# A new order of the last batch on every engine, with that batch's x added by an identity matmul

### Which function is being tuned?

```python
def reference(x, ctx, mask, Wq, bq, Wk, bk, Wv, bv, Wo, bo, gamma, beta, rs, router_w, down_w, up_w):
    # x (4, 512, 512), ctx (4, 64, 512); 16 heads of 32; 8 experts of 16, the best 2 are kept
    hs = layernorm(x)
    q, k, v = heads(hs @ Wq.T + bq), heads(ctx @ Wk.T + bk), heads(ctx @ Wv.T + bv)
    s = clip(where(mask, clip(q @ k.T / sqrt(32), -50, 50), -10000), -50, 50)
    delta = (softmax(s) @ v) @ Wo.T + bo
    x1 = x + layernorm(clip(rs, 0, 0.3) * delta) * gamma + beta
    n = layernorm(x1)
    w = softmax(n @ router_w.T)                  # (4, 512, 8)
    gate = w * top2_mask(w)
    a = silu(n @ down_w.T)                       # (4, 512, 8, 16)
    return x1 + (gate * a) @ up_w.T
```

### What was edited?

The last batch gets lists and programs of its own on four engines (`last_step`). They hold what the last step and the part behind it held, in another order, tile by tile instead of pair by pair: the second half of batch 2's up matmuls comes behind the last projection, between the down matmuls of batch 3. TensorE adds x1 itself: a matmul of the identity with the x tile in f32 opens each of the last four U banks, and the up matmuls accumulate on it. ScalarE and VectorE then copy two banks each into `up_out`, from where they are stored, each on a semaphore of its own; before, VectorE added all four banks to x. The programs of batches 0 to 2 keep their order (the `ahead` argument goes, since it was false only for the last batch). Left out of the diff are those lines, `cross`, `down`, which now take a list of tiles, and blank lines.

```diff
...
-R_LAST = ["S0", "S1", "S2", "S3", "q2", "q3", "S4", "S5", "S6", "S7", "W0", "W1", "U0", "U1", "W2", "W3", "U2", "U3"]
+R_LAST = ["S0", "S1", "S2", "S3", "q2", "q3", "S4", "S5", "S6", "S7", "W0", "W1", "U0", "W2", "U1", "W3", "U2", "U3", "U0+", "U1+", "U2+", "U3+"]
 T_STEP = ["n0", "n1", "h0", "h1", "h2", "h3", "n2", "n3", "c0", "c1", "a0", "c2", "c3", "a1"]
+T_LAST = ["n0", "n1", "n2", "n3", "c0", "c1", "a0", "c2", "c3", "a1", "n0+", "n1+", "n2+", "n3+", "a0+", "a1+"]
+V_LAST = ["f0", "v00", "f1", "v01", "v10", "v11", "v20", "f2", "f3", "v21", "v30", "v31", "f0+", "f1+", "f2+", "f3+"]
 V_STEP = ["f0", "f1", "v00", "v01", "v10", "v11", "v20", "v21", "f2", "f3", "v30", "v31"]
-def steps_of(order, first="", last=""):
+def steps_of(order, first, last):
-    parts[AFTER - 1] = [u for u in order if u[0] not in last]
+    parts[AFTER - 1] = last
-        self.all = [(part, u) for part in sorted(parts) for u in parts[part]]
+        self.all = [(part + u.count("+"), u.strip("+")) for part in sorted(parts) for u in parts[part]]
...
-    ring_r = Ring(4, {BEFORE: R_BEFORE, 0: R_FIRST, 1: R_STEP, 2: R_STEP, 3: R_LAST,
-                      AFTER: [f"U{t}" for t in range(NT)]}, apart="SU")
-    ring_t = Ring(2, {BEFORE: ["h0", "h1", "h2", "h3"], **steps_of(T_STEP, "na", "h"),
-                      AFTER: ["n0", "n1", "n2", "n3", "a0", "a1"]})
-    ring_v = Ring(2, {**steps_of(V_STEP, "f"), AFTER: ["f0", "f1", "f2", "f3"]})
+    ring_r = Ring(4, {BEFORE: R_BEFORE, 0: R_FIRST, 1: R_STEP, 2: R_STEP, 3: R_LAST}, apart="SU")
+    ring_t = Ring(2, {BEFORE: ["h0", "h1", "h2", "h3"], **steps_of(T_STEP, "na", T_LAST)})
+    ring_v = Ring(2, {**steps_of(V_STEP, "f", V_LAST)})
...
-            def store(bb, done):
-                for t in range(NT):
-                    sp.wait_ge(done, NT * bb + t + 1 if done is out_ok else t + 1)
-                    sp.dma_start(out_tiles[:, bass.ds(NT * bb + t, 1), :],
-                                 xs[:, bass.ds(NT * bb + t, 1), :]).then_inc(stored, 16)
-            for bb in range(B - 1):
-                store(bb, out_ok)
-            store(B - 1, last_ok)
+            for i in range(NT * (B - 1)):
+                sp.wait_ge(out_ok, i + 1)
+                sp.dma_start(out_tiles[:, bass.ds(i, 1), :], xs[:, bass.ds(i, 1), :]).then_inc(stored, 16)
+            for t in range(NT):
+                sp.wait_ge(last_ok[t], 1)
+                sp.dma_start(out_tiles[:, bass.ds(NT * (B - 1) + t, 1), :], up_out[:, bass.ds(t, 1), :]
+                             ).then_inc(stored, 16)
...
             def up(part, t):
                 if t % 2 == 0:
                     pe.wait_ge(t_free, ring_t.count(part, f"a{t // 2}"))
-                k = take(part, f"U{t}")
-                passes(ps_r[k][:, :], three(hidt_hi[:, t, :], hidt_lo[:, t, :], up_hi[:, :], up_lo[:, :])
-                       ).then_inc(u_full, 1)
-            def step(b, experts=True, ahead=True):
+                k = ring_r.bank(part, f"U{t}") if part == AFTER else take(part, f"U{t}")
+                passes(ps_r[k][:, :], three(hidt_hi[:, t, :], hidt_lo[:, t, :], up_hi[:, :], up_lo[:, :]),
+                       start=part != AFTER).then_inc(u_full, 1)
+            def x1_into(b, t):
+                k = take(AFTER, f"U{t}")
+                pe.wait_ge(x1_ok, NT * b + t + 1)
+                pe.matmul(ps_r[k][:, :], ident[:, :], xs[:, NT * b + t, :], start=True, stop=False)
+            def step(b, experts=True):
...
+            def last_step(b):
+                pe.wait_ge(kbd_ok, 4 * (b + 1))
+                pe.wait_ge(mm_free, ring_r.count(b - 1, "Q0"))
+                scores(b, 0)
+                pe.wait_ge(mm_free, ring_r.count(b - 1, "Q1"))
+                x1n_transpose(b, b - 1, 0)
+                scores(b, 1)
+                query(b, 2)
+                query(b, 3)
+                pe.wait_ge(mm_free, ring_r.count(b, "q2"))
+                scores(b, 2)
+                x1n_transpose(b, b - 1, 1)
+                down(b, (0,))
+                pe.wait_ge(mm_free, ring_r.count(b, "q3"))
+                scores(b, 3)
+                weigh(b, 0, 0)
+                x1n_transpose(b, b - 1, 2)
+                down(b, (1,))
+                weigh(b, 0, 1)
+                weigh(b, 1, 0)
+                weigh(b, 1, 1)
+                x1n_transpose(b, b - 1, 3)
+                att_transpose(b, 0)
+                weigh(b, 2, 0)
+                down(b, (2,))
+                down(b, (3,))
+                att_transpose(b, 1)
+                weigh(b, 2, 1)
+                project(b, 0)
+                hid_transpose(b, b - 1, 0)
+                weigh(b, 3, 0)
+                att_transpose(b, 2)
+                weigh(b, 3, 1)
+                project(b, 1)
+                up(b, 0)
+                att_transpose(b, 3)
+                project(b, 2)
+                up(b, 1)
+                hid_transpose(b, b - 1, 1)
+                project(b, 3)
+                x1n_transpose(AFTER, b, 0)
+                x1n_transpose(AFTER, b, 1)
+                down(AFTER, (0,))
+                up(b, 2)
+                down(AFTER, (1,))
+                x1n_transpose(AFTER, b, 2)
+                up(b, 3)
+                x1n_transpose(AFTER, b, 3)
+                down(AFTER, (2,))
+                x1_into(b, 0)
+                x1_into(b, 1)
+                hid_transpose(AFTER, b, 0)
+                down(AFTER, (3,))
+                up(AFTER, 0)
+                up(AFTER, 1)
+                x1_into(b, 2)
+                x1_into(b, 3)
+                hid_transpose(AFTER, b, 1)
+                up(AFTER, 2)
+                up(AFTER, 3)
             pe.wait_ge(ident_ok, 1)
             hs_transpose(BEFORE, 0, 0)
...
             for b in range(1, B - 1):
                 step(b)
-            step(B - 1, ahead=False)
-            x1n_transpose(AFTER, B - 1, 0)
-            x1n_transpose(AFTER, B - 1, 1)
-            down(AFTER, 0)
-            x1n_transpose(AFTER, B - 1, 2)
-            x1n_transpose(AFTER, B - 1, 3)
-            down(AFTER, 1)
-            hid_transpose(AFTER, B - 1, 0)
-            up(AFTER, 0)
-            up(AFTER, 1)
-            hid_transpose(AFTER, B - 1, 1)
-            up(AFTER, 2)
-            up(AFTER, 3)
+            last_step(B - 1)
         @block.scalar
         def _(act):
...
+            def finish(t):
+                act.wait_ge(u_full, ring_r.count(AFTER, f"U{t}"))
+                act.wait_ge(out_ok, NT * (B - 2) + t + 1)
+                act.copy(up_out[:, t, :], ps_r[ring_r.bank(AFTER, f"U{t}")][:, :]).then_inc(last_ok[t], 1)
+            def last_step(b):
+                exp_scores(b, 0)
+                x1_hi(b, 0)
+                exp_scores(b, 1)
+                query_hi(b, 2)
+                query_hi(b, 3)
+                exp_scores(b, 2)
+                x1_hi(b, 1)
+                cross(b, (0,))
+                x1_norm(b - 1, 2)
+                exp_scores(b, 3)
+                x1_hi(b, 2)
+                cross(b, (1,))
+                x1_norm(b - 1, 3)
+                hidden_tanh(b, 0)
+                x1_hi(b, 3)
+                att_hi(b, 0)
+                cross(b, (2,))
+                cross(b, (3,))
+                att_hi(b, 1)
+                exp_logits(b - 1, 0)
+                hid_hi(b, 0)
+                hidden_tanh(b, 1)
+                att_hi(b, 2)
+                x1_norm(b, 0)
+                take_up(b, b - 1, 0)
+                att_hi(b, 3)
+                exp_logits(b - 1, 1)
+                hid_hi(b, 1)
+                x1_hi(AFTER, 0)
+                x1_norm(b, 1)
+                x1_hi(AFTER, 1)
+                cross(AFTER, (0,))
+                take_up(b, b - 1, 1)
+                x1_norm(b, 2)
+                cross(AFTER, (1,))
+                x1_hi(AFTER, 2)
+                hidden_tanh(AFTER, 0)
+                exp_logits(b, 0)
+                x1_norm(b, 3)
+                x1_hi(AFTER, 3)
+                take_up(b, b - 1, 2)
+                cross(AFTER, (2,))
+                take_up(b, b - 1, 3)
+                hid_hi(AFTER, 0)
+                cross(AFTER, (3,))
+                hidden_tanh(AFTER, 1)
+                exp_logits(b, 1)
+                finish(0)
+                hid_hi(AFTER, 1)
+                finish(2)
...
             for b in range(1, B - 1):
                 step(b)
-            step(B - 1, ahead=False)
-            take_up(B - 1, B - 2, 2)
-            take_up(B - 1, B - 2, 3)
-            x1_hi(AFTER, 0)
-            x1_hi(AFTER, 1)
-            x1_norm(B - 1, 2)
-            x1_norm(B - 1, 3)
-            cross(AFTER, 0)
-            hidden_tanh(AFTER, 0)
-            exp_logits(B - 1, 0)
-            x1_hi(AFTER, 2)
-            x1_hi(AFTER, 3)
-            cross(AFTER, 1)
-            hid_hi(AFTER, 0)
-            hidden_tanh(AFTER, 1)
-            exp_logits(B - 1, 1)
-            hid_hi(AFTER, 1)
+            last_step(B - 1)
...
-            def router(part, bb, j):
```

(217 more changed lines are left out.)

2 lines of the change are left out of this document (1 added, 1 removed).

### Where does the old version spend its time?

One profiled execution on the slowest core, in us unless ns is written; L12 is line 12 of the kernel. 1 busy time (PEld: TensorE's weight loads), 2 busy tenths in 40 slices (PEclk: granted clock), 3 DMA queues, 4 the chain that ended last, 5 costly groups with the idle time before them and its releaser, 6 DMA issues.

```text
span 252.1 us, 3478 instructions
## 1 busy us (share of the span) xinstructions
PE 219.9 (87%) x1184; PEld 177.0 (70%) x1184; DVE 174.6 (69%) x414; ACT 111.5 (44%) x196; POOL 93.6 (37%) x160
## 2 busy tenths in 40 slices
PE   0399899799999999996999999999997899956483
PEld 0388574689886788984867889877777898835361
DVE  2666483759676797399777873987773829977654
ACT  2544764625117586433445864352543313250420
POOL 5840010299934334014853340155430001565100
PEclk9999999999999999999999999999996599985579
DMA  7899100523000000000220000001200000112004
GB/s 223 292 389 338 55 0 1 168 47 123 0 0 3 0 0 4 0 0 0 86 83 0 3 0 0 4 26 57 85 0 3 0 0 0 46 42 83 0 0 166
DMA packets 9316, 14.65 MB, mean 58 GB/s; under 512 B 1618, under 2 KB 2642, under 8 KB 9300
## 3 DMA queue, kind: packets, MB, share of 16 engines
q1 hardware_dynamic: 8704, 14.44, 16.5%
q10 hardware_dynamic: 596, 0.01, 0.1%
HBM read 10.25 MB, written 4.19 MB: 57 GB/s over the span
## 4 chain that ended last, share of the span: by engine, by line
PE 68%; DVE 12%; ACT 7%; issue 6%; DMA 4%; POOL 2%; SPq 1%; ACTq 0%; DVEq 0%
PE ps_r L335 40%; PE ps_v L414 9%; PE ps_t L359 7%; PE ps_r L402 5%; PE ps_v L445 4%; DMA wk<-wk_t 4%; DVE attt_lo L802 2%; ACT stage L614 2%; ACT wk L597 1%; DVE stage L846 1%; PE ps_v L448 1%; DVE xs L955 1%; DVE ln_st L792 1%; POOL n_rstd L1152 1%; ACT kbd L645 1%
## 5 line engine op out<-in xcount | busy, mean ns | idle before, releaser
L414 PE MATMUL ps_v<-vbd,stage 128*128 128x66 f32 x256 | 34.0, 288 | 2.2 <-DVE stage L846 1.5
L414 PEld LDWEIGHTS ps_v<-vbd,stage 128*128 128x128 f32 x256 | 32.9, 206 | 3.3 <-issue 1.8
L578 ACT CAST attt_hi<-ps_t 128x512 fp32r<-128x512 f32 x32 | 17.5, 589 | 26.5 <-PE ps_t L359 26.2
L335 PE MATMUL ps_r<-hst_hi,wq_hi 128*128 128x512 f32 x64 | 26.2, 410 | 0.0
L359 PE MATMUL ps_t<-ident,wk 128*128 128x128 f32 x128 | 20.8, 306 | 5.4 <-ACT wk L597 4.5
L335 PE MATMUL ps_r<-hst_hi,wq_lo 128*128 128x512 f32 x64 | 25.3, 395 | 0.0
L335 PE MATMUL ps_r<-wo_hi,attt_lo 128*128 128x512 f32 x64 | 25.3, 395 | 0.0
L335 PE MATMUL ps_r<-wo_hi,attt_hi 128*128 128x512 f32 x64 | 25.3, 395 | 0.0
L335 PE MATMUL ps_r<-wo_lo,attt_hi 128*128 128x512 f32 x64 | 25.2, 394 | 0.0
L335 PE MATMUL ps_r<-hst_lo,wq_hi 128*128 128x512 f32 x64 | 25.2, 394 | 0.0
L602 ACT ACTIVATE q_hi<-ps_r,bq_sb 128x512 fp32r<-128x512 f32 x16 | 11.0, 689 | 31.3 <-PE ps_r L335 31.3
(11 more groups left out here) (115 smaller groups left out, 487.7 us busy)
## 6 DMA issues: line engine op xcount, KB each, us to landing
out<-xs SPq DMA_DIRECT2D x16, 256.0 KB, 2.0
xs<-x SPq DMA_DIRECT2D x3, 1024.0 KB, 6.0
xs<-x SPq DMA_DIRECT2D x2, 512.0 KB, 4.3
wk<-wk_t SPq DMA_DIRECT2D x1, 1024.0 KB, 9.7
stage<-wq_t SPq DMA_DIRECT2D x1, 1024.0 KB, 11.9
xs<-wv_t SPq DMA_DIRECT2D x1, 1024.0 KB, 13.9
xs<-wo_t SPq DMA_DIRECT2D x1, 1024.0 KB, 15.9
stage<-ctx_t SPq DMA_DIRECT2D x1, 512.0 KB, 5.8
```

Of the source, the lines that this page charges most:

```text
L335: last = pe.matmul(dst, w, m, start=start and i == 0, stop=stop and i == n - 1)
L414: mmi = pe.matmul(ps_v[k][:, i * VW:(i + 1) * VW], probs[:, p, t * P:(t + 1) * P], vbd[:, b, p, :], start=True, stop=True)
L578: act.copy(dst, ps_t[ring_t.bank(part, use)][:, 0:c * P].rearrange("p (c n) -> p c n", c=c)).then_inc(done, 1)
```

### How long did it take before?

| what | value |
|---|---|
| time, median of 3 runs | 256.29 us (253.81 to 258.71) |
| profiled execution, own time | 253.81 us |
| span of its trace | 252.1 us |
| TensorE matmuls, busy | 219.9 us, 87% |
| VectorE busy | 174.6 us, 69% |
| ScalarE busy | 111.5 us, 44% |
| GpSimd busy | 93.6 us, 37% |
| granted TensorE clock, mean | 0.946 |

### Did it help?

The edit saved 3.8% of the run time.

| | median | lowest to highest | ratio to the kernel before |
|---|---|---|---|
| kernel before | 256.73 us | 252.37 to 258.71 | |
| changed kernel | 243.32 us | 242.35 to 245.79 | 0.9615, 95% interval 0.9558 to 0.9673 |
| changed kernel, on another chip | 243.77 us | 242.31 to 244.87 | 0.9482, interval 0.9432 to 0.9532 |

The kernel is faster by some 4 to 5%. The runs of the kernel before scatter by 6 us (in its later runs the mean granted clock went from 0.946 near 254 us down to some 0.92 near 258.5 us), and the ratios leave out runs over 1.5% above the fastest, which is why they show less than the medians. The traces compared here are of 253.81 us (span 252.1) and 243.28 us (span 240.4): 11.7 us of span.

What follows compares the result with a forecast made beforehand. The prediction took one chain through all engines, going by pairs of tiles, to bound the end of the kernel, TensorE most of the rest. Gains of 9.4 us less 2 left 7.4 off 256.3: 248.9 us, between 244.0 and 254.0.

Steps and rivals of the forecast that it cites:

- the holes near 190 us: In the last batch near 190 us, where the clock is 0.57: filling TensorE's holes may give 1 us more.
- two up groups that leave the stretch before W3: Before the last projection W3: two up groups, six matmuls, leave that stretch, for 1.4 us.
- the last tile's x1n comes 4 us sooner: Behind W3: with tiles 0 and 1 earlier and 2 and 3 one by one, tile 3's x1n comes about 4 us sooner.
- 1.5 us for down work in the gap: Behind W3: halves of the down work fill the gap before tile 3's x1n instead of following it, another 1.5 us.
- 1.5 us for the finish: At the end: VectorE's two additions go behind the last low part, the last two run on two engines; 1.5 us together.
- About 2 us given back: Last batch: 2 us taken off for identity matmuls in idle time, GpSimd's additions beside VectorE's residuals, and more engine crossings.
- The rival of the prediction: Early last batch: new waits keep TensorE at half clock, projections slip 8 us or more, about 258 us; slower had 0.07.

### Why was the prediction right in its direction and too small?

The forecast was 248.9 us between 244.0 and 254.0, faster with 0.72; measured were 243.3 us, 0.7 us below that range (the ratio of 0.9615, taken of the 256.3 us that the forecast started from, gives 246.4, inside it). The direction and the place were right; the size was a little over half: 7.4 us forecast, 11.7 measured between the traces, 13.4 between the medians. Laid over the traces, the terms of the forecast come to 4.4 us for the stretch with TensorE's two short waits near 190 us (forecast 1), 1.4 from W0 to the end of W3 (1.4), 3.9 for the last tile's x1n (4), 3.1 for the down work (1.5), minus 1.7 for the finish (plus 1.5), and 0.7 from ahead of the last batch, which the change does not touch: 11.7 us.

**The main cause.** The new order of the last batch makes the kernel faster; the identity matmuls do not. The new order alone took 242.0 us, and in a comparison side by side 242.15 where the changed kernel took 243.77; the identity part alone, in the old order, took 255.6 us, ratio 1.000. Of the order's gain, 5.8 us arise between the third group of scores and the end of W3, and 6.1 us behind W3 (5.25 with the identity matmuls in place). The moves within the new order were not tested one by one; only the clock's part in the first stretch was.

**The term that was mis-sized: the holes near 190 us.** The prediction gave "1 more" for filling them. Measured are 4.4 us from the third group of scores to the start of W0 (18.10 us before, 13.68 after); with the next term it is 5.8 us by W3's end (36.67 and 30.88). Two short waits of TensorE, 1.04 and 0.59 us, were followed by some 10 us at a mean clock of 0.57, at which the matmuls between them took up to twice their time. With idle matmuls in these waits and nothing moved, W0 came 3.0 us sooner; that is the clock. The remaining 2.8 us by W3's end come with the work that was moved, the down matmuls of batch 2, tile by tile, between the weighings, and the order of the other engines that goes with it: TensorE was busy for 30.41 of 30.88 us, all at full clock, where it had been busy for 34.40 of 36.67. The row with 0.57 was in view; as an estimate from it, the same work at full clock would have saved 8.48 x (1 - 0.57) = 3.6 us of those 10, and the prediction took 1.

**The term that was read wrongly: two up groups that leave the stretch before W3, 1.4 us.** They don't. The up matmuls of tiles 2 and 3 of batch 2 ran behind W3 in the kernel before as well, from 220.92 us on. What shortened W0 to W3 by 1.37 us is that the down matmuls of tiles 2 and 3 of batch 2 (some 1.9 us, from 205.44 us on before) now run ahead of W0, against a new wait of 0.35 us. The number fitted by chance.

**Right: the last tile's x1n comes 4 us sooner.** It ended 13.9 us behind W3 before and 10.0 us after: 3.9 us. With tiles 0 and 1 normalised before W3 is done, their low parts no longer hold the residuals of tiles 2 and 3, and those go one by one. That this is the reason is read from the order of the operations; no run changed it alone.

**Too small: 1.5 us for down work in the gap.** From the last x1n to the end of the last down matmul it was 7.6 us before (234.82 to 242.45) and is 4.5 us now (224.49 to 229.03): 3.1 us, although two identity matmuls, 1.72 us, now stand in it. The down matmuls of two tiles stand there in both kernels, but they take 1.2 us a tile at full clock, where the two tiles of before took 3.9 us at 0.54 (window 238 to 243 us). And TensorE goes on without a wait, where it had waited 2.6 us for the low parts: the tile before the last is ready for it meanwhile.

**Wrong in sign: 1.5 us for the finish.** From the last down matmul to the end it was 9.65 us and is 11.4 us. Taking the two additions (1.2 us) from ahead of the last low part saved 0.2 us: from gating's last product to the last up matmuls it was 1.60 us and is 1.40, since the transpose and the high part had run beside the additions all along. The last six up matmuls took 2.8 us, at a mean clock of 0.55, where they had taken 1.66 at 1.00, and from the last down matmul to gating's last product it took 0.9 us longer, for which see the next term. In the kernel without identity matmuls, whose additions were back, the finish was as long, and 1.72 us of identity matmuls ahead of it were gone: 1.6 us less in the median.

**About 2 us given back: near in size, not in what it is made of.** The prediction took 2 us off for identity matmuls in idle time, GpSimd's additions of batch 2 beside VectorE's residuals, and more crossings. The identity matmuls did not stay in idle time: two of them stood in the chain, at 0.86 us each where 0.59 had been assumed, and cost 1.6 us. GpSimd's additions, which now run until the end, held up two VectorE steps on the chain: the residual of tile 2 took 1.33 us beside one of them and that of tile 3 took 0.74 without; a step of the last gating took 1.51 us beside another, and 0.42 in the first half. Together that is 1.7 us. The kernel before had paid for the same overlap on its chain, and more. These are its GpSimd additions (start, us), beside which its two pairs of residuals, at 216.84 and 227.68 us, took 3.47 and 2.46 us, where two single ones take 1.48:

```profile
216.77 2.99 POOL L1162 TENSOR_TENSOR xs<-up_out,xs 128x512 f32<-128x512 f32 x2
...
227.65 1.27 POOL L1162 TENSOR_TENSOR xs<-up_out,xs 128x512 f32<-128x512 f32 x1
```

That was 3.0 us, so against the kernel before the additions gave nothing back. The Trainium skill, page "SBUF — State Buffer", section "SBUF: two separate sides", says that a VectorE operation with two SBUF inputs and a GpSimd operation that reads SBUF share a pair of ports as an exclusive lock, which the one that starts first holds for the whole instruction. The trace agrees: the gating step started at 230.16 us, GpSimd's addition ran from 230.11 to 231.39, and the step ended at 231.67, 0.28 us behind it.

**A gain ahead of W3 is kept only in part by a tail of pairs.** The new order up to W3 with the old order behind it took 251.1 us: it was 4.6 us ahead at W3's end and lost 1.7 in the tail, whose clock was 0.65 instead of 0.73. The idle matmuls too gained 3.0 us and lost 2.2. In both, what was gained ahead of a tail that goes by pairs was in part lost in it. The tail that goes tile by tile (25.1 us at 0.87 without the identity matmuls, where the same work by pairs took 32.9 at 0.65) has 3.0 us less of TensorE idle (11.6 instead of 14.6); the other 4.7 us are TensorE's busy time, at the higher clock. Two kernels are few to call this a rule.

The rival of the prediction, new waits early in the last batch that make the projections late, did not come true. Up to W3 there are two new waits of TensorE, 0.54 us ahead of the second group of scores and 0.35 us ahead of the last transposes of the attention result, and the clock stays at 1.00 behind both.

### What carries over to other kernels?

Price a hole of the tensor engine by the granted clock of the stretch behind it, not by its own length: here two waits of 1.04 and 0.59 us were followed by some 10 us in which the clock alone cost at least 3.0 us, while a wait of 1.05 us in the kernel with idle matmuls was followed by no fall. At the end of a pipeline, where little else is left to fill TensorE's waits, try the tiles one by one instead of by pairs: here the tail took 25.1 us instead of 32.9. Look for GpSimd operations beside VectorE steps of the chain: here they cost 3.0 us before and 1.7 after. And a matmul that "uses idle time" is free only if it ends before the thing that TensorE waits for: at 0.86 us each, two of them in the chain cost 1.6 us, and the vector additions that they replaced had been hidden but for 0.2 us.

### What did the runs show of the hardware that was not expected?

An f32 matmul of the identity with 512 columns is two records in the trace and takes 0.86 us at 2.4 GHz, 3.7 times the 0.23 us from start to start of an fp32r matmul of the same shape; in the old order, where the transposes ahead of them still ran at a clock of 0.50, two of them took 2.96 us.

The clock came back at different points of the same or nearly the same tail. In the kernel before, the last up matmuls ran at 2.4 GHz (1.66 us for six); in the kernel with idle matmuls and in the one with the new order up to W3 alone they ran at 1.2 GHz (2.9 us). What decides it was not settled.
